# Routing two batches at a time, and the normalised rows made on GpSimd

**Profile.** How to read it: one execution, slowest core, us unless ns; L and a number is a source line. 1 busy time by engine, 2 the same in 40 slices (tenths; PEclk the granted TensorE clock), 3 DMA queues, 4 the chain that set the end, 5 groups by cost and what they waited for, 6 DMA issues and landing times.

```text
span 994.1 us, 16116 instructions
## 1 busy us (share of the span) xinstructions
PE 657.2 (66%) x5084; PEld 591.5 (60%) x5084; DVE 534.8 (54%) x1859; ACT 343.1 (35%) x1116; POOL 338.5 (34%) x376
## 2 busy tenths in 40 slices
PE   1710000043787878877876299797898797999995
PEld 1510000021576666666664299797898797999994
DVE  4328886784668777777675244243343243444442
ACT  1310000001566666665774033232332232333331
POOL 3000000002552232232122383875867776232132
PEclk9965555565689998999999599898998899999997
DMA  8062111003430000000001375776665782112121
GB/s 239 21 106 32 35 23 17 13 0 127 134 121 13 33 23 11 33 23 12 34 28 38 111 231 136 214 221 175 183 173 143 217 233 43 21 32 32 22 35 18
DMA packets 83436, 83.41 MB, mean 84 GB/s; under 512 B 42825, under 2 KB 71473, under 8 KB 83249
## 3 DMA queue, kind: packets, MB, share of 16 engines
q0 software_dynamic: 26592, 59.84, 22.6%
q1 hardware_dynamic: 52288, 21.29, 9.0%
q10 hardware_dynamic: 4496, 1.57, 0.6%
HBM read 64.51 MB, written 18.12 MB: 83 GB/s over the span
## 4 chain that ended last, share of the span: by engine, by line
PE 32%; DVE 27%; POOL 13%; DMA 10%; issue 9%; ACT 6%; SPq 2%; POOLq 1%; ACTq 0%; DVEq 0%
PE bank L1006 10%; POOL wsplit L551 8%; PE bank L1021 6%; DMA wsplit<-in_W 5%; DVE align L1083 4%; PE bank L945 3%; PE bank L961 2%; DVE attention L1304 2%; DVE align L1081 2%; DVE mn L1080 2%; PE bank L866 2%; PE bank L900 2%; DVE nm L1298 1%; DMA out<-X,ids 1%; ACT attention L734 1%
## 5 line engine op out<-in xcount | busy, mean ns | idle before, releaser
L1006 PE MATMUL bank<-KZ,wsplit 128*128 128x256 f32 x1920 | 255.8, 287 | 13.2 <-POOL wsplit L551 11.7
L1006 PEld LDWEIGHTS bank<-KZ,wsplit 128*128 128x128 f32 x1920 | 244.0, 194 | 14.0 <-issue 14.0
L1360 DVE SCALAR_TENSOR_TENSOR bank<-bank,b2T,X 128x256 f32<-128x256 f32 x160 | 78.8, 493 | 216.0 <-ACT X L778 216.0
L778 ACT ACTIVATE X<-bank,b1T 128x256 f32<-128x256 f32 x160 | 75.8, 474 | 254.5 <-PE bank L1006 254.5
L1021 PE MATMUL bank<-wsplit,QT 128*128 128x256 f32 x960 | 144.9, 292 | 7.0 <-DVE QT L1351 4.7
L1021 PEld LDWEIGHTS bank<-wsplit,QT 128*128 128x128 f32 x960 | 127.9, 195 | 14.7 <-DVE QT L1351 8.0
L551 POOL TENSOR_TENSOR wsplit<-raw,wsplit 128x1024 fp32r<-128x1024 f32 x48 | 113.5, 2388 | 35.6 <-DMA wsplit<-in_W 34.5
L945 PE MATMUL bank<-ident,attention 128*128 128x128 f32 x384 | 70.0, 294 | 49.3 <-DVE attention L1304 29.1
L819 PE MATMUL bank<-CE,rowin 8*120 8x15 f32 x2 | 0.6, 365 | 147.5 <-DVE align L1117 147.5
L536 POOL DMA_DIRECT2D raw<-in_W x24 | 19.1, 795 | 222.9 <-DVE X L1142 216.3
L819 PEld LDWEIGHTS bank<-CE,rowin 8*120 8x120 f32 x2 | 0.5, 295 | 147.9 <-DVE align L1117 147.9
(11 more groups left out here) (223 smaller groups left out, 1156.4 us busy)
## 6 DMA issues: line engine op xcount, KB each, us to landing
raw<-in_W POOLq DMA_DIRECT2D x24, 1024.0 KB, 5.6
wsplit<-in_W POOLq DMA_DIRECT2D x24, 1024.0 KB, 9.2
X<-expert_rows SPq DMA_DIRECT2D x21, 256.0 KB, 2.7
expert_rows<-padrow SPq DMA_DIRECT2D x8, 260.0 KB, 3.3
X<-in_x SPq DMA_DIRECT2D x8, 256.0 KB, 5.1
dist_skewed<-align SPq DMA_DIRECT2D x4, 512.0 KB
align<-dist_skewed SPq DMA_DIRECT2D x4, 512.0 KB, 6.8
out<-X SPq DMA_DIRECT2D x8, 256.0 KB, 2.1
```

What stands on the lines that cost most here:

```text
L778: act.activation(silu[:, f % 2, :], HB[f % 3][:, 0, :], ACT.Silu, bias=b1T[:, e, f:f + 1]).then_inc(s_silu, 1)
L1006: last = pe.matmul(HB[f % 3][:, j, :], w[:, c, o], x[:, c, :], start=(c == 0 and k == 0), stop=(c == 1 and k == 2))
L1360: dve.scalar_tensor_tensor(HB[f % 3][:, 0, :], HB[f % 3][:, 1, :], b2T[:, e, f:f + 1], silu[:, f % 2, :], ALU.add, ALU.mult).then_inc(s_hb, 1)
```

**Timings so far.**

- median of 3 runs: 988.88 us (986.73 to 992.73)
- the profiled execution's own time: 995.84 us
- its span in the profile: 994.1 us
- TensorE busy: 657.2 us (66%)
- VectorE busy: 534.8 us (54%)
- ScalarE busy: 343.1 us (35%)
- GpSimd busy: 338.5 us (34%)
- last scatter of rows issued: 557.8 us
- 380 to 405 us, inside attention: TensorE, VectorE, ScalarE, GpSimd busy: 19.26, 18.41, 16.26, 8.47 us of 25

**Task.**

```python
x = layernorm(x); residual = x
xn = rms_norm(x, norm1_w)                      # norm1_w is one weight per column
xr = concat(xe*cos - xo*sin, xe*sin + xo*cos)  # xe, xo: even and odd columns of xn (rope)
h  = x + attention(xr)                         # 16 heads, 4 groups, causal
logits = rms_norm(h, norm2_w) @ router_w + router_b   # 8 experts
topv, topi = top_k(logits, 2); topw = softmax(topv)
out = residual_before + h + sum over the two experts of topw * expert(rms_norm(h))  # D_FF 1024
```

**Modification.**

1. A router round covers the batches that `ROUTED` lists: (0,1), (2,3), (4,5), then 6 alone and 7 alone. The first batch of a pair only stores its logits; the second batch's step runs the choice, the weights and the ranks on four row blocks instead of two. Eight rounds become five.
2. The ranks of n row blocks come from n+1 matmuls into one bank region, each on the one-hot blocks shifted by one block (zeros before and after), instead of five matmuls per batch.
3. GpSimd makes XN itself from X, with `r2*rs` as the scale; VectorE's XN step goes. norm1_w is multiplied into the cos and sin tables once, at the start.
4. `ROW`, `pos` and the scatter's semaphores have four buffers instead of two, and GpSimd scatters a pair's eight blocks in one go.

```diff
         LATE_POST = {4: "rr", 9: "hn", 13: "lg2", 14: "lg3", 15: "weights"}
+        ROUTED = {1: (0, 2), 3: (2, 2), 5: (4, 2), 6: (6, 1), 7: (7, 1)}
+        ROUND = {b: i for i, b in enumerate(ROUTED)}
         number = {}
         for name in PREP:
             number[name, 0] = len(number)
@@ -352,7 +356,7 @@
             for h in range(NH):
                 if h in AT_PREP and b + 1 < B:
                     number[AT_PREP[h], b + 1] = len(number)
-                if h in AT_POST and b >= 1:
...
+            def tables():
+
+                w2 = n1w[:, :].rearrange("p (i two) -> p i two", two=2)
+                we, wo2 = (w2[:, :, k].unsqueeze(1).to_broadcast([P, 2, D // 2]) for k in range(2))
+                pool.tensor_tensor(cosE[:, :, :], cos[:, :, :], we, ALU.mult)
+                link(pool.tensor_tensor(sinE[:, :, :], sin[:, :, :], we, ALU.mult))
+                pool.tensor_tensor(cos[:, :, :], cos[:, :, :], wo2, ALU.mult)
+                link(pool.tensor_tensor(sin[:, :, :], sin[:, :, :], wo2, ALU.mult))
+
             def rope(b):
-                pool.wait_ge(s_xn, b + 1)
+                for u in range(2):
+                    t = 2 * b + u
+                    last = pool.tensor_scalar(XN[:, u, :], X[:, t, :], mv[:, t, 0:1], r2[:, t:t + 1], ALU.subtract, ALU.mult)
+                link(last)
                 if b:
                     pool.wait_ge(s_mp, number["xt", b - 1] + 1)
                 x2 = XN[:, :, :].rearrange("p u (i two) -> p u i two", two=2)
                 xe, xo = x2[:, :, :, 0], x2[:, :, :, 1]
                 hd = D // 2
-                pool.tensor_tensor(XR[:, :, 0:hd], xe, cos[:, :, :], ALU.mult)
+                pool.tensor_tensor(XR[:, :, 0:hd], xe, cosE[:, :, :], ALU.mult)
                 link(pool.tensor_tensor(rt[:, :, :], xo, sin[:, :, :], ALU.mult))
                 link(pool.tensor_tensor(XR[:, :, 0:hd], XR[:, :, 0:hd], rt[:, :, :], ALU.subtract))
-                pool.tensor_tensor(XR[:, :, hd:D], xe, sin[:, :, :], ALU.mult)
+                pool.tensor_tensor(XR[:, :, hd:D], xe, sinE[:, :, :], ALU.mult)
                 link(pool.tensor_tensor(rt[:, :, :], xo, cos[:, :, :], ALU.mult))
                 pool.tensor_tensor(XR[:, :, hd:D], XR[:, :, hd:D], rt[:, :, :], ALU.add).then_inc(s_xr, 1)
...
             def rows_out(c):
 
-                q = c % 2
-                pool.wait_ge(s_pos, c + 1)
+                q = c % 4
+                pool.wait_ge(s_pos, min(c // 2, 3) + c // 7 + 1)
...
             pool.wait_ge(s_w, 16 * NW)
+            tables()
             pool.wait_ge(s_x1, 2 * B)
             pool.wait_ge(s_bT, 1)
+            pool.wait_ge(s_r2, 1)
             fetch(0)
...
-                if b >= 2:
-                    rows_out(b - 2)
+                if b - 2 in ROUTED:
+                    first, n = ROUTED[b - 2]
+                    for c in range(first, first + n):
+                        rows_out(c)
...
-                    pe.wait_ge(s_oh, b + 1)
-                    pe.matmul(f[:, 0:P], tri[:, :], wide(oh[:, 0, :]), start=True, stop=True)
-                    pe.matmul(f[:, P:2 * P], tri[:, :], wide(oh[:, 1, :]), start=True, stop=False)
-                    pe.matmul(f[:, P:2 * P], ones[:, :], wide(oh[:, 0, :]), start=False, stop=True)
-                    pe.matmul(f[:, 2 * P:3 * P], ones[:, :], wide(oh[:, 0, :]), start=True, stop=False)
-                    last = pe.matmul(f[:, 2 * P:3 * P], ones[:, :], wide(oh[:, 1, :]), start=False, stop=True)
+                    pe.wait_ge(s_oh, ROUND[b] + 1)
+                    n = 2 * ROUTED[b][1]
+                    copies = P // ((n + 1) * NE)
+                    for k in range(n + 1):
+                        rows = oh[:, 4 - k:5 - k + n, :].rearrange("p c e -> p (c e)").unsqueeze(1).to_broadcast([P, copies, (n + 1) * NE])
+                        last = pe.matmul(f[:, 0:copies * (n + 1) * NE], (ones if k else tri)[:, :], rows, start=(k == 0), stop=(k == n))
...
+            dve.tensor_tensor(r2[:, :], r2[:, :], rs[:, :], ALU.mult).then_inc(s_r2, 1)
...
-                if b:
-                    dve.wait_ge(s_xr, b)
-                for u in range(2):
-                    t = 2 * b + u
-                    last = dve.scalar_tensor_tensor(XN[:, u, :], Z[:, z, u, :], r2[:, t:t + 1], n1w[:, :], ALU.mult, ALU.mult)
-                last.then_inc(s_xn, 1)
...
                 elif name == "hn":
                     dve.wait_ge(s_r3, b + 1)
-                    if b >= 2:
-                        dve.wait_ge(s_sct[q], 64 * (b // 2))
+                    if b >= 4:
+                        dve.wait_ge(s_sct[b % 4], 64)
                     for u in range(2):
-                        last = dve.scalar_tensor_tensor(ROW[:, q, u, 0:D], Z[:, z, u, :], r3[:, u:u + 1], n2w[:, :], ALU.mult, ALU.mult)
+                        last = dve.scalar_tensor_tensor(ROW[:, b % 4, u, 0:D], Z[:, z, u, :], r3[:, u:u + 1], n2w[:, :], ALU.mult, ALU.mult)
                     last.then_inc(s_hn, 1)
-                elif name in ("lg", "lg2", "lg3"):
-                    bc = lambda t: t.unsqueeze(2).to_broadcast([P, 2, NE])
-                    d8 = down8[:, :].unsqueeze(1).to_broadcast([P, 2, NE])
-                    if name == "lg":
-                        m, free = filled(name, b)
-                        l3 = flat(m).rearrange("p (u e) -> p u e", u=4)[:, 0:2, 0:NE]
-                        dve.tensor_tensor(lg[:, :, :], l3, rbias[:, :].unsqueeze(1).to_broadcast([P, 2, NE]), ALU.add).then_inc(free, 1)
-                        read_out(dve, "lg", b)
-                        link(dve.tensor_reduce(m12[:, :, 0], lg[:, :, :], AX, ALU.max))
-                        link(dve.tensor_tensor(eq[:, :, :], lg[:, :, :], bc(m12[:, :, 0]), ALU.is_equal))
-                        link(dve.tensor_tensor(eq[:, :, :], eq[:, :, :], d8, ALU.mult))
-                    elif name == "lg2":
-                        link(dve.tensor_reduce(wm[:, :], eq[:, :, :], AX, ALU.max))
-                        link(dve.tensor_tensor(oh1[:, :, :], eq[:, :, :], bc(wm[:, :]), ALU.is_equal))
-                        dve.tensor_scalar(ROW[:, q, :, D + 1], wm[:, :], -1.0, float(NE), ALU.mult, ALU.add)
-                        link(dve.scalar_tensor_tensor(lg2[:, :, :].rearrange("p u e -> p (u e)"), oh1[:, :, :].rearrange("p u e -> p (u e)"), -3e38,
-                                                      lg[:, :, :].rearrange("p u e -> p (u e)"), ALU.mult, ALU.add))
-                        link(dve.tensor_reduce(m12[:, :, 1], lg2[:, :, :], AX, ALU.max))
+                elif name == "lg":
+                    m, free = filled(name, b)
+                    k = 2 * (b - ROUTED.get(b, (b, 1))[0])
+                    l3 = flat(m).rearrange("p (u e) -> p u e", u=4)[:, 0:2, 0:NE]
+                    ins = dve.tensor_tensor(lg[:, k:k + 2, :], l3, rbias[:, :].unsqueeze(1).to_broadcast([P, 2, NE]), ALU.add)
+                    ins.then_inc(free, 1)
+                    if b in ROUTED:
+                        route("lg1", b)
+                elif b in ROUTED:
+                    route(name, b)
+
+            def route(name, b):
+                first, k = ROUTED[b]
+                n, q = 2 * k, first % 4
+                bc = lambda t: t.unsqueeze(2).to_broadcast([P, n, NE])
+                d8 = down8[:, :].unsqueeze(1).to_broadcast([P, n, NE])
+                col = lambda i: ROW[:, q:q + k, :, D + i]
+                two = lambda t: t[:, 0:n].rearrange("p (q u) -> p q u", q=k)
+                if name == "lg1":
+                    read_out(dve, "lg", b)
+                    link(dve.tensor_reduce(m12[:, 0:n, 0], lg[:, 0:n, :], AX, ALU.max))
+                    link(dve.tensor_tensor(eq[:, 0:n, :], lg[:, 0:n, :], bc(m12[:, 0:n, 0]), ALU.is_equal))
+                    link(dve.tensor_tensor(eq[:, 0:n, :], eq[:, 0:n, :], d8, ALU.mult))
+                elif name == "lg2":
+                    link(dve.tensor_reduce(wm[:, 0:n], eq[:, 0:n, :], AX, ALU.max))
+                    link(dve.tensor_tensor(oh1[:, 0:n, :], eq[:, 0:n, :], bc(wm[:, 0:n]), ALU.is_equal))
+                    dve.tensor_scalar(col(1), two(wm), -1.0, float(NE), ALU.mult, ALU.add)
+                    link(dve.scalar_tensor_tensor(lg2[:, 0:n, :].rearrange("p u e -> p (u e)"), oh1[:, 0:n, :].rearrange("p u e -> p (u e)"), -3e38,
+                                                  lg[:, 0:n, :].rearrange("p u e -> p (u e)"), ALU.mult, ALU.add))
+                    link(dve.tensor_reduce(m12[:, 0:n, 1], lg2[:, 0:n, :], AX, ALU.max))
+                elif name == "lg3":
+                    dve.tensor_tensor(ed[:, 0:n], m12[:, 0:n, 1], m12[:, 0:n, 0], ALU.subtract).then_inc(s_lg, 1)
+                    link(dve.tensor_tensor(eq[:, 0:n, :], lg2[:, 0:n, :], bc(m12[:, 0:n, 1]), ALU.is_equal))
+                    link(dve.tensor_tensor(eq[:, 0:n, :], eq[:, 0:n, :], d8, ALU.mult))
+                    link(dve.tensor_reduce(wm[:, 0:n], eq[:, 0:n, :], AX, ALU.max))
```

(87 more changed lines are left out.)

**Forecast.** TensorE and VectorE pace each other head by head in the attention stage, VectorE's router work setting the pace in a batch's last heads; 13 - 1.5 + 1.2 + 3.6 + 2 = 18 us gained, giving 971 us, range 961 to 982 us.

**After the run.** Run time went down by 0.9%.

The changed kernel took 981.52 us (median of 20 runs, 975.86 to 989.13), the kernel before 991.39 us on the same count (986.73 to 994.37): ratio 0.991, 95% interval 0.9889 to 0.993. That is 9.9 us gained where 18 us were forecast. The profiled executions differ by a little more, 994.1 and 981.1 us of span; the one of before was itself 4.5 us above its median (995.84 us), the one of after 1.3 us (982.85 us).

The account below looks back on a forecast made before the run.

Parts of the forecast that it names:

- Rounds taken out of three batches: Attention stage, after batches 0, 2 and 4: TensorE's waits and rank matmuls go, about 4.3 us a batch or 13 us.
- 1.5 us back for wider rounds: The five rounds that stay have operands of 32 columns instead of 16 but are mostly fixed cost: 1.5 us lost.
- XN (the weighted normalised rows) off VectorE: VectorE's 0.88 us for XN leaves each batch, ahead of heads VectorE paces: 0.6 us in six batches, 3.6 us gained.
- four linked router steps: Attention stage, VectorE, 391.22 to 393.10 us: four linked router operations stand before the transposed block's copy, 1.9 us in all.
- The start, 2 us gained: GpSimd makes XN right after r2, beside VectorE's copies; rope comes 1.1 us earlier, the second rope more, about 2 us together.
- GpSimd's extra work fits into its waits: GpSimd's added work and the pair's eight scatters fit into its waits; no time was counted for them.
- Rounds 6 and 7 with three rank matmuls instead of five: The single rounds of the last two batches have fewer rank matmuls on TensorE: 1.2 us gained.
- Slower by a lower clock in the expert stage: TensorE's lower granted clock through the 435 us expert stage: 6% costs 26 us, kernel 997 us; slower by over 1%: 0.04.

**Why the gain came, and why it was half of the forecast.**

The main cause of the measured outcome is that three of eight batches no longer have a router round (the choice of two experts, the weights and the ranks). With eight rounds again, and all the rest of the change in place, the kernel took 992.47 us beside 993.32 us for the kernel before (ratio 0.9996, 0.9972 to 1.002); with five rounds the ratio is 0.991 (0.9889 to 0.993). The stretch of one batch, from GpSimd's residual add of one batch to that of the next, takes 31.5 us without a round where it took 35.2 us, both at TensorE's full granted clock.

The forecast was 971 us, 18 us under the 988.88 us known then; measured were 981.52 us, 9.9 us under a median that more runs put at 991.39 us. The time lies half a microsecond inside the range that was given, 961 to 982 us; the size of the gain was forecast at nearly double, and a time within 1% of the kernel before had been given a chance of 0.19. Step by step:

- **Rounds taken out of three batches, 13 us, with 1.5 us back for wider rounds, and XN (the weighted normalised rows) off VectorE, 3.6 us.** The path was right: VectorE's router steps and the rank matmuls held the heads up (at full clock TensorE waits 3.5 us for VectorE's copies in a stretch before and 1.1 us in one without a round, and is busy 27.8 and 26.1 us). The size was a little too high, and the agreement of the sum, 15.1 us, with the traces is in part luck: the five middle stretches shrank by 17.2 us against the first trace of before and by 14.5 us against a second one, but both traces of before had two or three stretches at a lower granted clock and the changed kernel one. At full clock the five went from 176.0 to 163.2 us, 12.8 us. A batch that loses its round gains 3.7 us and not 4.3 us; XN put back on VectorE leaves such a stretch at 31.5 us. XN's 0.88 us gave nothing there, since Z (the normalised rows), the step ahead of it, grew from 0.73 to 1.5 us beside GpSimd's rope. In batches with a round XN's move gave 1.0 us, but by a way that was not foreseen: of the 1.9 us that the prediction read for four linked router steps, 1.0 us was two of them stretched from about 0.2 to 0.67 us beside rope, and with XN on GpSimd rope runs earlier.
- **The start, 2 us gained.** This step failed, and it is the larger part of what is missing: the start, from VectorE's last statistics step to the residual add of batch 0, became 3.7 us longer. The prediction let GpSimd make XN right after the scale, beside VectorE's copies. It read the wait of rope for XN, but not what stood between on GpSimd in the new order, nor what XN costs there: two weight fetches and a clearing (2.3 us) now follow the wait for the scale, and XN takes 2.44 us on GpSimd against 0.88 us on VectorE. Then GpSimd's weight subtraction ran beside Z of batch 1, and Z took 4.75 us instead of 0.73 us ahead of the first maxima. With the fetches put ahead of the wait the start was 4.6 us shorter than in the changed kernel, and with Z of batch 1 made early as well 8.1 us; the kernel then took 978.94 us, ratio 0.9867 (0.9831 to 0.9903).
- **"GpSimd's extra work fits into its waits."** In GpSimd's own time it did: it still waited 5 to 29 us for each residual add. What failed is that its work was taken as free for VectorE. By the Trainium skill, *SBUF — State Buffer*, "Who interferes with whom", VectorE and GpSimd share a pair of ports as an exclusive lock: a VectorE `tensor_scalar` in a two-port mode contends with GpSimd, and whichever of the two issues first holds the pair for its whole instruction; a VectorE step with two SBUF inputs contends with a GpSimd step that reads SBUF. The traces agree: Z's two instructions took 4.75 us beside two weight subtractions of together 4.72 us, and 0.73 us where GpSimd was idle.
- **Rounds 6 and 7 with three rank matmuls instead of five, 1.2 us gained.** This step failed too, the sign was wrong. From the residual add of batch 6 to TensorE's first matmul on expert rows the changed kernel takes 48.0 us where the two traces of before have 47.6 and 47.2 us. The stretch up to batch 7's add grew from 22.2 to 25.2 us because TensorE's granted clock fell to its lower level of 1.2 GHz there (0.80 on average instead of 1.00), which costs more than the matmuls left out. With five rank matmuls again, the result of two of them unused, the stretch took 22.3 us at a clock of 1.00, and the whole way to the experts 46.4 us.
- **Slower by a lower clock in the expert stage**, the way named for the other side, did not come: the experts took 427.1 us in both first traces.

The balance, against the mean of the two traces of before: the five middle stretches give 15.9 us, about 3 us of it by the clock, the start costs 3.8 us, and everything from the residual add of batch 5 to the experts costs 1.8 us. That leaves 10.3 us, and 9.9 us were measured. Of the 18.3 us forecast, 5.8 us were lost in the start and 3 us behind the middle.

Open: why the experts took 430 us in the traces of the two kernels with a repaired start, against 425 to 427 us in the others. TensorE's waits for the weights that GpSimd converts were 1.3 to 1.7 us longer in them than in the changed kernel; the rest has no cause yet, and the time gained at the start is only partly seen in their medians. Open too is whether the change makes falls of the clock in the middle rarer: the changed kernel had one there in each of three traces that differ only in their start, but with five rank matmuls, whose middle is the same program, there were two.

**What to carry to other kernels.**

Work that is mostly fixed cost per instruction gains when it runs for two batches at once (a router step of 32 columns took 0.19 us, one of 16 columns 0.17 us); what a step is worth is seen in the length of the batches that lose it, and here it was 3.7 us a batch. Compare such lengths only at the same granted clock: one fall of the clock made a stretch of the same work 0.8 to 2.9 us longer here. When a step moves to another engine, read that engine's whole program order around it: what now stands behind the new wait, what the step costs there, and which steps of VectorE run at the same moment, since GpSimd's work is not free for VectorE. Removing TensorE work near the end of a dense stretch is worth looking at again in the trace, for the granted clock may fall earlier.

**What the runs showed of the hardware.**

- A GpSimd `tensor_scalar` of 128x256 in fp32 with two columns as scalars took 1.22 us, while the same shape with one column and a constant took 0.48 us in the expert stage. VectorE's step for XN took 0.48 us.
- VectorE's `tensor_scalar` of 128x256 took 0.40 us alone, 0.75 us beside rope and 2.4 us beside GpSimd's 128x1024 subtraction. Even a step of 128x4 went from 0.17 to 0.65 us beside rope.
- With three rank matmuls in each single round the granted clock fell from 1.00 to 0.50 14.5 to 14.8 us after batch 6's add in the four kernels with pairs, and 16.4 us after it with eight rounds. With five, in three traces out of three, it stayed at 1.00 for 24 us or more. The same stretch of work took 25.2 us with fewer matmuls and 22.3 us with more.
